# One load for the first half of x, a shorter bias product, and W2's signs in another place, in a post-norm transformer block

## What was changed

- The first half of x is loaded by one DMA of 128 rows of 4 KB in place of two with rows of 2 KB. Rounding and subtracting still go by the three pieces, and the first two wait for the same load.
- VectorE sums the products of the query weights and the key bias over the two row groups (`wq_bk`), so that the bias needs one product against ones per column block in place of two.
- ScalarE rounds M's high half as soon as M is summed, without the wait for the two bias columns `wv_lo[.., D:DV]`; VectorE makes these columns after M's parts and `xt_low(0)`.
- The value tile 5 is computed after score tile 3, and taken at j == 3.
- The signs are made in four parts. W1's first part comes before the exponentials of tile 0 and three after it; W2's four parts come after the last `v_high`, where the whole sign of W2 was at j == 0.

```diff
--- before.py
+++ after.py
@@ -87,9 +87,13 @@
 
 
 
+        def xt_half(h):
+            return p_f[:, h, :].rearrange("p (c n) -> p c n", c=DC)
+
         def xt_raw(n):
             a, b = PIECES[n]
-            return p_f[:].rearrange("p h n -> p (h n)")[:, DC * a:DC * b].rearrange("p (c n) -> p c n", c=DC)
+            first = a // HALF * HALF
+            return xt_half(a // HALF)[:, :, a - first:b - first]
         h_f = p_f[:].rearrange("p a (c n) -> p (a c) n", n=HALF)
         RH = 4
 
@@ -101,6 +105,8 @@
             abs_w = sb_early("abs_w", [P, 2, D * FF // P])
             wqk = sb_early("wqk", [P, DC, 2 * D + 2])
             wv_raw = sb_early("wv_raw", [P, DC, D])
+
+            wq_bk = sb_early("wq_bk", [P, DC, D])
             tern_raw = sb_early("tern_raw", [P, 2, D * FF // P])
             v_f = sb_early("v_f", [P, TILES, DV])
         wq, bq_bk, wk = wqk[:, :, 0:D], wqk[:, :, D:D + 2], wqk[:, :, D + 2:]
@@ -144,11 +150,11 @@
 
         wqk_loaded = [sem(f"wqk_loaded{f}") for f in range(DC)]
         wv_loaded, bv_loaded, cols_loaded = sem("wv_loaded"), sem("bv_loaded"), sem("cols_loaded")
-        xt_loaded = [sem(f"xt_loaded{n}") for n in range(len(PIECES))]
+        xt_loaded = [sem(f"xt_loaded{h}") for h in range(NH)]
         tern_loaded = [sem("w1_loaded"), sem("w2_loaded")]
         x_loaded = [sem(f"x_loaded{h}") for h in range(NH)]
         out_stored = sem("out_stored")
-        const_set, bqk_set, dot_set = sem("const_set"), sem("bqk_set"), sem("dot_set")
+        const_set, bqk_set, dot_set, wq_bk_set = sem("const_set"), sem("bqk_set"), sem("dot_set"), sem("wq_bk_set")
         m_psum, bias_psum, dot_summed = sem("m_psum"), sem("bias_psum"), sem("dot_summed")
         m_hi_act, m_hi_dve, m_lo_set = sem("m_hi_act"), sem("m_hi_dve"), sem("m_lo_set")
         wv_hi_set, wv_lo_set, wb_hi_set, wb_lo_set, bias_set = sem("wv_hi_set"), sem("wv_lo_set"), sem("wb_hi_set"), sem("wb_lo_set"), sem("bias_set")
@@ -187,17 +193,15 @@
         @block.sync
         def _(sp):
 
-            def load_piece(n):
-                a, b = PIECES[n]
-                piece = x_t[P * DC * a:P * DC * b].rearrange("(p c n) -> p c n", p=P, c=DC)
-                sp.dma_start(xt_raw(n), piece).then_inc(xt_loaded[n], 16)
+            def load_x(h):
+                half = x_t[h * P * DC * HALF:(h + 1) * P * DC * HALF].rearrange("(p c n) -> p c n", p=P, c=DC)
+                sp.dma_start(xt_half(h), half).then_inc(xt_loaded[h], 16)
 
             for f in range(DC):
                 sp.dma_start(wqk[:, f, :], w_qk[f, :, :]).then_inc(wqk_loaded[f], 16)
-            load_piece(0)
-            load_piece(1)
+            load_x(0)
             sp.dma_start(wv_raw[:], w_v).then_inc(wv_loaded, 16)
-            load_piece(2)
+            load_x(1)
             sp.dma_start(v_bias[:, 0:D], v_rows).then_inc(bv_loaded, 16)
             sp.dma_start(tern_raw[:, W1, :], w1_t.rearrange("p a b -> p (a b)")).then_inc(tern_loaded[W1], 16)
             sp.dma_start(tern_raw[:, W2, :], w2_t.rearrange("p a b -> p (a b)")).then_inc(tern_loaded[W2], 16)
@@ -243,9 +247,9 @@
                                                 start=f == 0, stop=f == DC - 1)
                 last.then_inc(m_psum, 1)
 
+                pe.wait_ge(wq_bk_set, DC)
                 for c in range(DC):
-                    last = products(ps_bias[:, c, :], [(wq[:, f, c * P:(c + 1) * P], bq_bk[:, f, :])
-                                                       for f in range(DC)])
+                    last = products(ps_bias[:, c, :], [(wq_bk[:, DC - 1, c * P:(c + 1) * P], ones[:, 0:2])])
                 last.then_inc(bias_psum, 1)
 
             def values(j):
@@ -452,8 +456,8 @@
             scores(0)
             scores(1)
             values(4); g_unit(2); scores(2)
-            g_unit(3); values(5); scores(3)
-            scores(4)
+            g_unit(3); scores(3)
+            values(5); scores(4)
             values(6); scores(5)
             values(7); scores(6)
             total_w2(); scores(7)
@@ -478,22 +482,23 @@
         def _(act):
             def xt_high(n):
                 a, b = PIECES[n]
-                act.wait_ge(xt_loaded[n], 16)
+                act.wait_ge(xt_loaded[a // HALF], 16)
                 nc.scalar.activation(xt_hi[:, :, a:b], xt_raw(n), ACT.Copy).then_inc(xt_hi_set, 1)
 
             def setup():
                 xt_high(0)
-
-                act.wait_ge(wb_lo_set, 1)
+                act.wait_ge(m_psum, 1)
                 nc.scalar.activation(m_hi[:, 0, :], ps_m[:, 0, 0:D], ACT.Copy, scale=SCALE).then_inc(m_hi_act, 1)
                 xt_high(1)
                 act.wait_ge(wv_loaded, 16)
                 nc.scalar.activation(wv_hi[:, :, 0:D], wv_raw[:], ACT.Copy).then_inc(wv_hi_set, 1)
                 xt_high(2)
 
-            def sign(n):
+            def signs(n, parts):
                 act.wait_ge(tern_loaded[n], 16)
-                nc.scalar.activation(tern[n], tern_raw[:, n, :], ACT.Sign).then_inc(sign_set, 1)
+                for k in parts:
+                    some = slice(k * PART, (k + 1) * PART)
+                    nc.scalar.activation(tern[n][:, some], tern_raw[:, n, some], ACT.Sign).then_inc(sign_set, 1)
 
             def sums(n, parts):
 
@@ -583,7 +588,7 @@
             g_high(0)
             g_high(1)
             sums(W1, range(PARTS))
-            sign(W1)
+            signs(W1, [0])
             for j in range(TILES):
                 exponentials(j)
                 if j == 1:
@@ -592,12 +597,13 @@
                     v_high(j - 1)
                 p_high(j)
                 if j == 0:
-                    sign(W2)
+                    signs(W1, [1, 2, 3])
                 elif j <= PARTS:
                     sums(W2, [j - 1])
                 if j == 1:
                     g_high(DC + 1)
             v_high(TILES - 1)
+            signs(W2, range(PARTS))
             load_gelu()
             for k in range(3):
                 normalise(k)
@@ -636,25 +642,29 @@
                 nc.vector.memset(zero[:], 0.0).then_inc(const_set, 1)
                 nc.vector.memset(part_sum[:], 0.0).then_inc(const_set, 1)
                 nc.vector.memset(v_bias[:, D + 1:DV], 0.0).then_inc(const_set, 1)
-                for f in range(DC):
-                    dve.wait_ge(wqk_loaded[f], 16)
+                dve.wait_ge(wqk_loaded[0], 16)
+                nc.vector.tensor_scalar(wq_bk[:, 0, :], wq[:, 0, :], bq_bk[:, 0, 1:2], None, ALU.mult).then_inc(wq_bk_set, 1)
+                dve.wait_ge(wqk_loaded[1], 16)
+                dve.wait_ge(wq_bk_set, 1)
+                nc.vector.scalar_tensor_tensor(wq_bk[:, 1, :], wq[:, 1, :], bq_bk[:, 1, 1:2], wq_bk[:, 0, :],
+                                               ALU.mult, ALU.add).then_inc(wq_bk_set, 1)
                 nc.vector.tensor_tensor(bqk[:], bq_bk[:, :, 0], bq_bk[:, :, 1], ALU.mult).then_inc(bqk_set, 1)
                 dve.wait_ge(bqk_set, 1)
                 nc.vector.tensor_reduce(dot_sum[:], bqk[:], AX_X, ALU.add).then_inc(bqk_set, 1)
                 dve.wait_ge(m_psum, 1)
-                nc.vector.tensor_scalar(wv_hi[:, :, D:DV], ps_m[:, :, D:D + 2], SCALE, None, ALU.mult).then_inc(wb_hi_set, 1)
-                dve.wait_ge(wb_hi_set, 1)
-                nc.vector.scalar_tensor_tensor(wv_lo[:, :, D:DV], ps_m[:, :, D:D + 2], SCALE,
-                                               wv_hi[:, :, D:DV].bitcast(F32), ALU.mult, ALU.subtract).then_inc(wb_lo_set, 1)
                 nc.vector.tensor_scalar(m_hi[:, 1, :], ps_m[:, 1, 0:D], SCALE, None, ALU.mult).then_inc(m_hi_dve, 1)
                 for k, m_high in ((1, m_hi_dve), (0, m_hi_act)):
                     dve.wait_ge(m_high, 1)
                     nc.vector.scalar_tensor_tensor(m_lo[:, k, :], ps_m[:, k, 0:D], SCALE, m_hi[:, k, :].bitcast(F32),
                                                    ALU.mult, ALU.subtract).then_inc(m_lo_set, 1)
                 xt_low(0)
+                nc.vector.tensor_scalar(wv_hi[:, :, D:DV], ps_m[:, :, D:D + 2], SCALE, None, ALU.mult).then_inc(wb_hi_set, 1)
+                dve.wait_ge(wb_hi_set, 1)
+                nc.vector.scalar_tensor_tensor(wv_lo[:, :, D:DV], ps_m[:, :, D:D + 2], SCALE,
+                                               wv_hi[:, :, D:DV].bitcast(F32), ALU.mult, ALU.subtract).then_inc(wb_lo_set, 1)
                 xt_low(1)
                 dve.wait_ge(bias_psum, 1)
-                nc.vector.tensor_scalar(g_bias[:], ps_bias[:, :, 1], SCALE, None, ALU.mult).then_inc(bias_set, 1)
+                nc.vector.tensor_scalar(g_bias[:], ps_bias[:, :, 0], SCALE, None, ALU.mult).then_inc(bias_set, 1)
                 dve.wait_ge(wv_hi_set, 1)
                 nc.vector.tensor_tensor(wv_lo[:, :, 0:D], wv_raw[:], wv_hi[:, :, 0:D].bitcast(F32),
                                         ALU.subtract).then_inc(wv_lo_set, 1)
@@ -694,7 +704,7 @@
             def ternary(n, part):
 
                 dve.wait_ge(cut_set, n + 1)
-                dve.wait_ge(sign_set, n + 1)
```

(6 more changed lines are left out.)

## The computation

```python
def attn(x, W, b):                      # x (8, 1024, 256), W (768, 256)
    qkv = jnp.einsum('bsd,fd->bsf', x, W) + b
    q, k, v = jnp.split(qkv, 3, axis=-1)
    attn = jnp.einsum('bik,bjk->bij', q, k) / k.shape[-1]
    attn = jax.nn.softmax(attn, axis=1)
    return jnp.einsum('bij,bjk->bik', attn, v)

def ternary(w):
    scale = jnp.maximum(jnp.mean(jnp.abs(w)), 1e-08)
    return jnp.clip(jnp.round(w / scale), -1.0, 1.0)

def ffn(x, W1, b1, W2, b2):             # W1 (1024, 256), W2 (256, 1024)
    h = jax.nn.gelu(jnp.einsum('bsd,fd->bsf', x, ternary(W1)) + b1, approximate=False)
    return jnp.einsum('bsf,df->bsd', h, ternary(W2)) + b2

x = layernorm(x + attn(x, W, b))
x = layernorm(x + ffn(x, W1, b1, W2, b2))
```

## The kernel as it stood

| what | value |
|---|---|
| two timed runs | 102.48 and 113.55 us (the latter with a disturbed die), median 108.02 us |
| the profiled execution | 103.15 us, span 101.4 us on its slowest core |
| granted TensorE clock | 0.990 to 1.000 on all cores |
| TensorE busy | 95.4 us (94% of the span) |
| VectorE, ScalarE, GpSimd busy | 77.5, 60.7, 34.4 us |
| chain that ended last | TensorE 82%, DMA 7% (the load of xt), VectorE 2%, ScalarE 2% |
| loads, us from issue to landing | wqk 3.3, xt in 256 KB pieces 6.2, xt second half 8.5, wv 7.7 |
| signs of W2 on ScalarE | 1.91 us from 22.16 us on |

### Profiler output for the unedited kernel

How to read it: one execution, slowest core, us unless ns; L and a number is a source line. 1 busy time by engine, 2 the same in 40 slices (tenths; PEclk the granted TensorE clock), 3 DMA queues, 4 the chain that set the end, 5 groups by cost and what they waited for, 6 DMA issues and landing times.

```text
span 101.4 us, 1609 instructions; the slowest of 8 cores (99.7 to 101.4 us)
## 1 busy us (share of the span) xinstructions
PE 95.4 (94%) x547; PEld 83.3 (82%) x547; DVE 77.5 (76%) x167; ACT 60.7 (60%) x103; POOL 34.4 (34%) x68
## 2 busy tenths in 40 slices
PE   5997999999999999999999999999999999999930
PEld 5886988888778888888888889888898988899920
DVE  1128378796899999998969979879988778685770
ACT  5005648999993999779800426248998456852030
POOL 0000100100382333534810844972292151305250
PEclk9999999999999999999999999999999999999999
DMA  2789999930000000000000000000000001100223
GB/s 71 216 199 324 306 307 263 278 139 0 0 3 0 0 0 3 6 0 0 0 0 0 0 0 6 3 0 0 0 0 0 0 0 54 56 3 22 82 103 103
DMA packets 2456, 6.46 MB, mean 64 GB/s; under 512 B 272, under 2 KB 784, under 8 KB 2192
## 3 DMA queue, kind: packets, MB, share of 16 engines
q1 hardware_dynamic: 2448, 6.36, 20.8%
HBM read 5.31 MB, written 1.05 MB: 63 GB/s over the span
## 4 chain that ended last, share of the span: by engine, by line
PE 82%; DMA 7%; DVE 2%; issue 2%; ACT 2%; SPq 1%; POOL 1%; POOLq 1%; ACTq 0%; DVEq 0%
PE psum L222 57%; PE psum L373 13%; DMA p_f<-in_x_t 7%; PE psum L372 6%; PE psum L369 2%; PE psum L395 2%; DVE g_lo L676 1%; PE psum L370 1%; SPq L196 1%; PE psum L287 1%; ACT g_hi L510 1%; ACT xt_hi L482 1%; POOLq L42 1%; POOL rstd L898 1%; PE psum L292 0%
## 5 line engine op out<-in xcount | busy, mean ns | idle before, releaser
L373 PE MATMUL psum<-v_hl,p_hi 128*128 128x512 f32 x56 | 20.0, 395 | 0.0
L532 ACT ACTIVATE x<-x,shift,rstd 128x256 f32<-128x256 f32 x11 | 6.6, 599 | 18.9 <-POOL shift L902 18.8
L372 PE MATMUL psum<-v_hl,p_lo 128*128 128x256 f32 x56 | 15.7, 280 | 0.0
L222 PE MATMUL psum<-xt_hi,g_lo 128*128 128x512 f32 x32 | 12.7, 398 | 0.1
L549 ACT ACTIVATE p_f<-psum,column 128x512 f32<-128x512 f32 x16 | 10.7, 687 | 3.3 <-PE psum L222 3.3
L222 PE MATMUL psum<-xt_hi,g_hi 128*128 128x512 f32 x32 | 12.5, 391 | 0.0
L222 PE MATMUL psum<-xt_lo,g_hi 128*128 128x512 f32 x32 | 12.5, 390 | 0.0
L373 PEld LDWEIGHTS psum<-v_hl,p_hi 128*128 128x128 f32 x56 | 10.5, 188 | 2.1
L720 DVE TENSOR_TENSOR p_lo<-p_f,p_hi 128x1024 fp32r<-128x1024 f32 x8 | 11.4, 1427 | 0.5 <-ACT p_hi L522 0.5
L898 POOL TENSOR_TENSOR rstd<-mean_var,neg_half 128x1 f32<-128x1 f32 x16 | 9.9, 617 | 3.7 <-DVE mean_var L751 3.7
L372 PEld LDWEIGHTS psum<-v_hl,p_lo 128*128 128x128 f32 x56 | 10.6, 188 | 0.4
(11 more groups left out here) (106 smaller groups left out, 223.2 us busy)
## 6 DMA issues: line engine op xcount, KB each, us to landing
tern_raw<-in_w_t SPq DMA_DIRECT2D x2, 1024.0 KB, 12.5
x<-in_x SPq DMA_DIRECT2D x2, 512.0 KB, 15.1
out<-x SPq DMA_DIRECT2D x3, 256.0 KB, 2.4
wqk<-in_w_qk SPq DMA_DIRECT2D x2, 257.0 KB, 3.3
p_f<-in_x_t SPq DMA_DIRECT2D x2, 256.0 KB, 6.2
p_f<-in_x_t SPq DMA_DIRECT2D x1, 512.0 KB, 8.5
wv_raw<-in_w_v SPq DMA_DIRECT2D x1, 256.0 KB, 7.7
out<-x SPq DMA_DIRECT2D x2, 128.0 KB, 1.9
```

Of the source, the lines that this page charges most:

```text
L222: last = nc.tensor.matmul(dst, lhs, rhs, start=start and n == 0, stop=stop and n == len(terms) - 1)
L372: nc.tensor.matmul(*low, start=False, stop=False)
L373: last = nc.tensor.matmul(*high, start=False, stop=j == TILES - 1)
L532: nc.scalar.activation(x1[:, i, :], x1[:, i, :], ACT.Identity, bias=shift[:, k:k + 1], scale=rstd[:, k:k + 1]).then_inc(normed_act, 1)
```

## A guess before measuring

TensorE, busy without a gap from the first score, was taken to set the end. The 0.5 us gain was hidden, the first score came 0.25 us later, the rest unchanged: 102.7 us from 102.5, range 101.6 to 103.8.

## Measured

Change in run time: +2.7%.

| | before | changed |
|---|---|---|
| timed executions that the ratio compares | 102.23 to 102.48 us | 104.47 to 105.84 us (left out as too far above the fastest: 106.52 and 106.88 us) |
| ratio to before | 1 | 1.0272, 95% interval 1.0217 to 1.0327 |
| first score product, by core | 13.51 to 14.69 us | 14.04 to 14.41 us on four cores, 16.26 and 18.45 us on two (cores 6 and 7: 14.61 and 14.76 us) |

The kernel became 2.7% slower.

What follows compares the result with a forecast made beforehand.

Steps and rivals of the forecast that it cites:

- Behind the first score nothing changes: From the first score product to the end TensorE is busy without a gap; moved value tile and W2 signs don't touch this.
- The 0.5 us of shorter bias products end in a wait: Before g: half the bias products go, about 0.5 us, but TensorE then has nothing to do before xt_hi.
- The load lands at about 8.4 us, g starts about 1 us later, the score 0.2 to 0.3 us later: Start of the kernel: the joined load delays g's start, g finishes some 0.4 us later, scores begin at about 14.95 us.
- the vanished wait of 0.27 us: Before the first score product: TensorE's wait for g_lo, 0.27 us, vanishes because the values behind g are bound by TensorE.
- A later start of TensorE costs only its length: From g to the first score: TensorE begins g about 1 us later, later products ready without waits, the rest unchanged.
- One core stands for eight, and the load for its likeliest landing: Start of the kernel: reckoned from one profile's rows, first score at 14.69 us, with the joined load expected at about 8.4 us.
- The strongest other way: Load of x: 4 KB rows bring the half by 7.5 us, scores begin at 14.1, 101.9 us; no chance of its own.

## Looking back

### Why the prediction was wrong

The forecast was 102.7 us with a range of 101.6 to 103.8, no measurable change; measured were 104.5 to 105.8 us, 2.7% over before.

**The main cause.** With the first half of x in one load, TensorE has nothing to do between the last product for M and the first for g until all of that half has landed. On about half of the cores (51 of 94; before, 3 of 198) the granted clock falls from 1.00 to 0.50 (2.4 to 1.2 GHz) in this wait or up to 1.3 us after it, and the products for g, and on some cores the first value products, then run at half speed for some microseconds; the slowest of eight cores sets the time. With two loads again and everything else changed, the time was that of before (ratio 0.9967, interval 0.9921 to 1.0012; 3 of 80 cores fallen); with the joined load alone in the kernel before, the loss was there (1.0261 from two executions, interval 1.0153 to 1.0368; 18 of 36 cores fallen). The loss on single cores, from the two profiles:

| core | g starts, before → changed | from there to the first score | first score |
|---|---|---|---|
| 2 (clock fell) | 8.17 → 10.18 us, +2.01 | 5.69 → 8.27 us, +2.58 | 13.86 → 18.45 us |
| 4 (clock fell) | 8.05 → 9.03 us, +0.98 | 5.68 → 7.23 us, +1.55 | 13.73 → 16.26 us |
| 3 (clock held) | 8.16 → 8.66 us, +0.50 | 5.70 → 5.75 us, +0.05 | 13.86 → 14.41 us |

More than half of the loss on a fallen core is the clock (2.58 of 4.59 us, 1.55 of 2.53 us), the rest the later start. Behind the first score the cores take the same: 104.9 - 18.45 = 86.45 us on core 2 and 100.3 - 14.04 = 86.26 us on core 5 of the changed kernel, 100.2 - 13.86 = 86.34 us on core 2 of the kernel before.

The Trainium skill, page "TensorE: Matmul & The Clock Gate", section "HAM oscillation — how this bites in real kernels", tells of a kernel in which a wait of TensorE for a DMA puts its clock back, and the next products start cold. The granted clock of 0.50 behind the wait of 2.98 us on core 2 agrees with that. Not every fall here looks so: with the joined load alone in the kernel before, core 2 began g at 9.65 us with its first products at full rate, and the clock fell only at about 10.6 us.

**Step by step.**

- *Behind the first score nothing changes.* Right: from there to the end it is 86.34 us before and 86.26 to 86.45 us after. The moved value tile and the signs of W2 cost and gain nothing that the runs resolve.
- *The 0.5 us of shorter bias products end in a wait.* Right: 0.50 us instead of 0.95, and a longer idle time behind them. With the eight bias products put back in the changed kernel, three executions took 105.11 to 107.22 us, no less.
- *The load lands at about 8.4 us, g starts about 1 us later, the score 0.2 to 0.3 us later.* Near in its outcome where the clock held, on cores 0, 1, 3 and 5: the first score moved by +0.52, +0.40, +0.55 and -0.10 us, 0.34 us on average. The terms were too large there: the load was in at 7.62 to 7.98 us, and g started 0.87, 0.36 and 0.50 us later and 0.16 us earlier. On core 6, the slowest core before, on whose rows the sum was made, the load was in at 8.11 us, g began 0.75 us later, and the scores began at 14.61 us instead of 14.69, the wait for g_lo being gone. The sum has a slip too: g ready 0.4 us later less the vanished wait of 0.27 us makes 0.13 us, not 0.2 to 0.3; it is too small to matter.
- *A later start of TensorE costs only its length.* This is the step that failed. The prediction saw that TensorE would wait longer and reckoned every product behind the wait at the durations of before. On core 2 the last eight products for g took 1.91 us instead of 1.10, and all work from the first product of g to the first score 8.27 us instead of 5.69.
- *One core stands for eight, and the load for its likeliest landing.* This failed too. In the rows of core 6 a wait of 0.27 us for g_lo stood to be won; the seven others were ahead of it before and had none of that to give. And the slowest of eight cores sees the latest of eight landings: 9.50 us in the profile, 1.1 us later than reckoned, and 10.71 us in the profile with the eight bias products put back.
- *The strongest other way* was named on the faster side, 101.9 us by an earlier landing. On the cores whose load was early (7.62 to 7.98 us) the first score did stand at 14.04 to 14.41 us, but these cores had been at 13.63 to 14.14 us before, so there was little to gain. The risk lay on the slower side, and the prediction gave 5% to it.

**What separates the clock from the mere lateness.** With six warm-up products behind the bias products of the changed kernel g started at 8.50 to 9.43 us on seven cores and at 10.96 us on one, and the clock stayed at 1.00 on all eight cores of the profile (3 of 32 fell over four executions): first score at 16.63 us on the latest core, against 18.45 us on the core of the changed kernel that had started g at 10.18. From g to the first score that core took 5.67 us, the other 8.27. In time the filling gave less: 103.04 us in one execution, 104.76, 104.83 and 105.47 us in the others. Only three such products were too few: the load came at 9.63 us on one core, TensorE still stood for 2.69 us, and the clock fell. With two loads, both waited for before the first rounding, a function table load that had moved behind these waits held ScalarE for another 1.28 us; TensorE waited 1.90 to 3.23 us, 28 of 32 cores fell and the loss was 4.1%.

**Still open.** How much of the 2.7% is the wait for the whole half, and how much that one transfer with rows of 4 KB lands later. With two transfers and one wait for both the loss was 1.7% (interval 0.8 to 2.6%), so the wait alone brings a loss; whether the single transfer adds to it is not shown. Open is also why the clock falls on one core and holds on another after a longer wait.

### What to carry to other kernels

Before two loads on the way to the first products are merged, look at what TensorE does until the merged one lands: small first pieces give it work between waits, and this can be worth more than the transfers' own time. A wait in front of TensorE is to be priced with the risk of a fallen clock behind it and over the slowest of all cores, not by its length on one. Work taken away just ahead of such a wait gained nothing here.

### What the runs showed of the hardware

- The length of the wait just before g doesn't settle alone whether the clock falls. In the kernel with two loads and one wait for both it held at 1.00 on core 4 through a wait of 2.98 us and fell on core 2 after one of 1.72 us; in the changed kernel with the eight bias products back it fell on core 5 after one of 0.99 us.
- The fall need not come in the wait. On core 2 of the changed kernel it came at about 9.1 us, a microsecond before g; with the joined load alone in the kernel before it came on core 2 at about 10.6 us, g having begun at 9.65; with three warm-up products on core 0 at about 11.4 us, g having begun at 10.31.
- On core 2 of the changed kernel the granted clock was 0.50 in every stretch of a microsecond from 10 to 15 us, with 0.54 in those next to them, so from about 9.1 to 15.9 us, although TensorE was busy again from 10.18 us. On core 4, busy again from 9.03 us, it was down from about 9.2 to 12.6 us.
- The profile's granted clock doesn't show every slow stretch. It is 1.00 from 1 to 4 us, where twelve warm-up passes took 2.93 us on every core; in the wait before g the same twelve took 1.58 us on seven cores. So at the start the lengths of the products have to be read, not the clock alone.
- The same load, on the same queue position, was taken up by ScalarE between 7.27 and 10.71 us on different cores and executions. Two loads of half the size for the same bytes were in by 8.89 us on all 32 cores of four profiles.
- A second wait ahead of ScalarE's first function moved the automatic table load of 1.28 us from 0.72 us to behind both waits (7.55 to 8.59 us).
